# Two-layer graph network: edge activations held on the chip, odd node tiles computed again in the last stage

### What does this kernel compute?

```python
h = relu(layernorm(x))
msg = relu(concat(h[src], h[dst], w) @ W1 + b1) @ W2 + b2
agg = segment_max(msg, dst)                       # 0 without an edge
x = x + relu(concat(h, agg) @ U1 + c1) @ U2 + c2
h = relu(layernorm(x))
g = (h @ W)                                       # all nodes
agg = segment_sum(g[src] * norm, dst) + g / deg + bias
a = where(agg >= 0, agg, 0.01 * agg)
mean, var = a.mean(0), a.var(0)                   # over 50000 nodes
x = x + (a - mean) * rsqrt(var + 1e-5) * gamma + beta
```

### What does the change do?

Stage 2: edge activations stay in SBUF for all 49 steps (`acte`), of the node activations only the even tile's is stored, for all 49 steps; the odd tile's is used for the statistics and dropped. The leaky ReLU is the maximum of `psum + bias` and `0.01*psum + 0.01*bias`, where VectorE reads the first from PSUM and ScalarE makes the second. The multiplication by W comes before the one by the degree factor, and the edge work comes first in the step. Stage 3: the odd tile's activation is computed again from its input rows and the saved layer-norm coefficients `ln_t` (four transposes, one matmul by W, leaky ReLU); the index columns of the scatter are copied by VectorE. Stage 1: the bias `b2` is folded into `c1` (`c1e`), so the scan reads the messages from PSUM, and both node tiles of a step use one PSUM bank for `u1a`.

Cut to its core:

```diff
--- before.py
+++ after.py
...
+            dve.wait_ge(s_c1e, 1)
+            v.tensor_tensor(c1e[:, :], bank[1][:, 1:2], c1c[:, :], ALU.add).then_inc(s_c1e, 1)
...
+                    wait(dve, a_nb1, i + 1)
+                    v.tensor_copy(ln_t[:, cols(i, 3 * J)], rs1[k % 2][:, 2 * J:5 * J]).then_inc(a_ln, 1)
...
-                    wait(dve, a_ms, i + 1)
+                    wait(dve, a_msg, i + 1)
...
-                        scan[k % 2][:, :], keepb[k][:, :], ms[k % 2][:, :],
+                        scan[k % 2][:, :], keepb[k][:, :], BM[:, :],
...
-                    s.activation(zr[k % 2][:, :], BZ[:, :], ACT.Relu, bias=c1c[:, :]).then_inc(a_zr, 1)
+                    s.activation(zr[k % 2][:, :], BZ[:, :], ACT.Relu, bias=c1e[:, :]).then_inc(a_zr, 1)
...
-                    s.activation(zn[2 * (k % 2) + d][:, :], (BN, BM)[d][:, :], ACT.Relu, bias=c1c[:, :]).then_inc(a_nzn, 1)
-                def message_bias(i, k, h):
-                    wait(act, a_msg, i + 1)
-                    wait(act, a_scan, i - 1)
-                    s.activation(ms[k % 2][:, :], BM[:, :], ACT.Identity, bias=b2c[:, :]).then_inc(a_ms, 1)
+                    s.activation(zn[2 * (k % 2) + d][:, :], BN[:, :], ACT.Relu, bias=c1c[:, :]).then_inc(a_nzn, 1)
...
-                    if there(back(1, i, k, h)[0]):
-                        message_bias(*back(1, i, k, h))
...
-                        node_hidden(*back(1, i, k, h)[:2], 1)
...
                         s.activation(ze[k2][:, :], BZ[:, :], ACT.Relu, bias=b1c[:, :]).then_inc(a_ze, 1)
+                    if there(back(1, i, k, h)[0]):
+                        node_hidden(*back(1, i, k, h)[:2], 1)
...
-                    if d == 0:
-                        wait(pe, a_nzn, 2 * i - 1)
-                    else:
-                        wait(pe, a_ms, i + 1)
-                    mm((BN, BM)[d][:, :], u1a[:, :], tn[d][:, :], start=True, stop=True).then_inc(a_npre, 1)
+                    wait(pe, a_nzn, 2 * i + d)
+                    mm(BN[:, :], u1a[:, :], tn[d][:, :], start=True, stop=True).then_inc(a_npre, 1)
...
-                        for d in range(2):
-                            node_pre(i - 1, d)
+                        node_pre(i - 1, 0)
...
+                    if there(back(1, i, k, h)[0]):
+                        node_pre(i - 1, 1)
+                    if there(i):
...
-                        wait(pe, a_nzn, 2 * i)
+                        wait(pe, a_scan, i)
...
+                mm(bank[1][:, 1:2], u1b[:, :], b2c[:, :], start=True, stop=True).then_inc(s_c1e, 1)
...
-        spare = xn + xe + x1n
-        kept = spare + [sb(f"kept{n}", [P, G]) for n in range(3 * KEPT - len(spare))]
...
+        acte_loop = sb("acte", [P, LOOP_END * G])
+        acte_rest = [sb(f"acte{n}", [P, G]) for n in range(EG - LOOP_END)]
+        def acte(i):
+            if not isinstance(i, int):
+                return acte_loop[:, bass.ds(i * G, G)]
+            return acte_loop[:, i * G:(i + 1) * G] if i < LOOP_END else acte_rest[i - LOOP_END][:, :]
...
+        zm = [sb(f"zm{n}", [P, G]) for n in range(2)]
+        def node_act(k, d):
+            return zn[k] if d == 0 else zm[k % 2]
...
-                    wait(dve, b_scan, i + 1)
-                    wait(dve, b_w, i - 1)
-                    v.tensor_tensor(ze[k % 2][:, :], scan[k % 2][:, :], hd[k][:, :], ALU.mult).then_inc(b_wd, 1)
...
+                    wait(dve, b_w, i + 1)
+                    wait(dve, b_act, i)
+                    v.tensor_tensor(BE[:, :], BW[:, :], hd[k][:, :], ALU.mult).then_inc(b_wd, 1)
+                def leaky(to, of, of_slope):
+                    return v.scalar_tensor_tensor(out=to, in0=of[:, :], scalar=biasc[:, :], in1=of_slope[:, :],
+                                                  op0=ALU.add, op1=ALU.max)
...
-                        leaky(nodes[d], hn[2 * k2 + d]).then_inc(b_nact, 1)
...
+                        if d == 0:
+                            wait(dve, b_an[k], 16 * h)
+                        leaky(node_act(k, d)[:, :], BN[d], hn[2 * (k % 2) + d]).then_inc(b_nact, 1)
...
+                def edge_activation(i, k, h):
                     wait(dve, b_we, i + 1)
-                    if not kept_tile(i, 2):
-                        wait(dve, b_ae[k2], 16 * fill2(k, h))
-                    leaky(edges, ms[k2]).then_inc(b_act, 1)
+                    leaky(acte(i), BE, ms[k % 2]).then_inc(b_act, 1)
...
                     if there(back(2, i, k, h)[0]):
+                        edge_activation(*back(2, i, k, h))
                         node_activation(*back(2, i, k, h))
                     if there(back(1, i, k, h)[0]):
                         degree_step(*back(1, i, k, h))
                     if there(back(2, i, k, h)[0]):
-                        activation(*back(2, i, k, h))
+                        all_statistics(*back(2, i, k, h))
...
                 def edge_bias(i, k, h):
-                    wait(act, b_w, i + 1)
+                    wait(act, b_wd, i + 1)
                     wait(act, b_act, i - 1)
-                    s.activation(ms[k % 2][:, :], BW[:, :], ACT.Identity, bias=biasc[:, :]).then_inc(b_we, 1)
...
-                    for d in range(2):
-                        k4 = 2 * (k % 2) + d
-                        wait(act, b_nact, 2 * i + d + 1)
-                        act.dma_start(block_rows(act_d, 2 * i + d), zn[k4][:, :]).then_inc(b_an[k4], 16)
+                    s.activation(ms[k % 2][:, :], BE[:, :], ACT.Identity, bias=biasc_slope[:, :],
+                                 scale=SLOPE).then_inc(b_we, 1)
...
+                def store_nodes(i, k, h):
+                    wait(act, b_nact, 2 * i + 1)
+                    act.dma_start(block_rows(act_d, i), zn[k][:, :]).then_inc(b_an[k], 16)
                 def step(i, k, h):
+                    if there(back(3, i, k, h)[0]):
+                        store_nodes(*back(3, i, k, h))
                     if there(i):
                         source_rows(i, k, h)
+                    if there(back(2, i, k, h)[0]):
+                        edge_bias(*back(2, i, k, h))
...
-                    if there(back(2, i, k, h)[0]):
-                        edge_bias(*back(2, i, k, h))
...
                             s.activation(hn[2 * (b[1] % 2) + d][:, :], BN[d][:, :], ACT.Identity,
-                                         bias=biasc[:, :]).then_inc(b_nb, 1)
-                    if there(back(2, i, k, h)[0]) and not kept_tile(back(2, i, k, h)[0], 0):
-                        store_nodes(*back(2, i, k, h))
-                        store_edges(*back(2, i, k, h))
-                steps(act, EG, step, 4, KEPT)
-                for i in range(EG, EG + 2):
+                                         bias=biasc_slope[:, :], scale=SLOPE).then_inc(b_nb, 1)
...
                 def times_w(i, k, h):
-                    wait(pe, b_wd, i + 1)
-                    wait(pe, b_we, i)
-                    mm(BW[:, :], wg[:, :], ze[k % 2][:, :], start=True, stop=True).then_inc(b_w, 1)
+                    wait(pe, b_scan, i + 1)
+                    wait(pe, b_wd, i)
+                    mm(BW[:, :], wg[:, :], scan[k % 2][:, :], start=True, stop=True).then_inc(b_w, 1)
...
                         node_transposes(*back(1, i, k, h))
+                        times_w(*back(1, i, k, h))
                     if there(i):
                         edge_rows(i, k, h)
                     if there(back(1, i, k, h)[0]):
                         for d in range(2):
                             wait(pe, b_nrelu, 2 * (i - 1) + d + 1)
-                            wait(pe, b_nb, 2 * (i - 1) + d - 1)
+                            wait(pe, b_nact, 2 * (i - 1) + d - 1)
                             mm(BN[d][:, :], wg[:, :], tn[d][:, :], start=True, stop=True).then_inc(b_nw, 1)
-                        times_w(*back(1, i, k, h))
...
+        BT, BM, BY = bank[0], bank[1], [bank[2:4], bank[4:6], bank[6:8]]
+        ox = [[xg[k][:, 0:G] for k in range(4)], [xg[k][:, G:2 * G] for k in range(4)], [he[k][:, :] for k in range(4)]]
+        oa = hd
+        hr = h1n[0:2]
+        ua = ms
+        oy = [keepb[0:2], ze, scan]
+        oo = [zn, keepb[2:4] + h1n[2:4], hn]
+        ln = [sb(f"ln{n}", [P, 3 * J]) for n in range(2)]
...
                 def scatter(i, k, h):
-                    hold(g, o_put[k], 64 * h)
-                    g.tensor_copy(put_idx[k][:, :], put_t[:, cols(i, J)]).then_inc(o_pi, 1)
                     hold(g, o_pi, i + 1)
-                    hold(g, o_sum, 3 * i + 3)
+                    hold(g, o_sum[2], i + 1)
                     with g.If(late > 0):
                         g.dma_start(block_rows(acte_d, i), hn[k][:, :]).then_inc(o_keep, 16)
                         hold(g, o_keep, 16 * i + 16)
-                    for d in range(2):
-                        hold(g, o_st[2 * (k % 2) + d], 16 * fill2(k, h) + 16)
+                    hold(g, o_st[k], 32 * h + 32)
                     for j in range(J):
...
```

(173 more changed lines are left out.)

104 lines of the change are left out of this document (33 added, 71 removed).

### Where does the old version spend its time?

The page is one execution under the profiler, slowest core; times in us unless marked ns, Lnnn a source line. Parts: engine busy times, 40 slices in busy tenths (PEclk is TensorE's granted clock), DMA queues, the critical chain, the costliest instruction groups (busy, mean ns, idle before and its releaser), DMA issues. The chain is left out here.

```text
span 1528.5 us, 25079 instructions
## 1 busy us (share of the span) xinstructions
PE 1106.5 (72%) x4920; PEld 698.5 (46%) x4920; DVE 994.1 (65%) x2571; ACT 866.3 (57%) x1767; POOL 1050.2 (69%) x1041
## 2 busy tenths in 40 slices
PE   1399888988889888889887188888897465444440
PEld 0255545545555455454554165556665333333330
DVE  3579777778678677787777188888898432322230
ACT  0278777777677676777777155555555443333320
POOL 2657777777777777777774577777884366665665
PEclk9999999999999998999999599999999555555555
DMA  2346655655656655656554499999994999998761
GB/s 70 114 148 202 193 185 184 204 179 194 198 178 191 200 186 180 204 191 212 179 200 165 153 349 369 368 370 374 371 306 144 366 404 405 366 340 298 234 205 43
DMA packets 202024, 359.93 MB, mean 235 GB/s; under 512 B 36189, under 2 KB 40480, under 8 KB 201978
## 3 DMA queue, kind: packets, MB, share of 16 engines
q1 hardware_dynamic: 117603, 209.61, 39.9%
q10 hardware_dynamic: 53014, 93.32, 16.0%
q0 software_dynamic: 31360, 56.51, 12.6%
HBM read 209.56 MB, written 157.51 MB: 240 GB/s over the span
## 5 line engine op out<-in xcount | busy, mean ns | idle before, releaser
L302 POOL DMA_INDIRECT xg<-in_x,get_idx x392 | 415.9, 1061 | 156.8 <-issue 111.3
L1098 POOL DMA_INDIRECT xg<-h_d,get_idx x196 | 235.9, 1203 | 80.9 <-issue 71.4
L1325 POOL DMA_INDIRECT out_x<-hn,put_idx x196 | 190.7, 973 | 133.1 <-issue 101.4
L684 POOL DMA_INDIRECT h_d<-he,put_idx x196 | 196.0, 1000 | 80.5 <-issue 51.3
L287 DVE BATCH_NORM_STATS2 st<-xg 128x6 f32<-128x256 f32 x196 | 69.6, 417 | 142.9 <-DMA xg<-in_x,get_idx 142.9
L927 ACT ACTIVATE hn<-xn,nb,rs 128x128 f32<-128x128 f32 x392 | 160.5, 485 | 0.6 <-DVE nb L837 0.6
L895 ACT ACTIVATE h1n<-x1n,nb,rs 128x128 f32<-128x128 f32 x392 | 155.7, 481 | 1.7 <-DVE nb L768 1.7
L1397 DVE TENSOR_TENSOR hn<-bank,xg 128x512 f32<-128x512 f32 x49 | 33.9, 691 | 188.2 <-DMA out_x<-hn,put_idx 180.4
L1266 PE MATMUL bank<-ident,xg 128*128 128x128 f32 x392 | 81.1, 289 | 75.3 <-ACT xg L1213 75.3
L994 PE MATMUL bank<-u,zn 128*128 128x128 f32 x784 | 134.7, 324 | 0.0
L994 PEld LDWEIGHTS bank<-u,zn 128*128 128x128 f32 x784 | 114.1, 224 | 26.6 <-issue 26.6
(11 more groups left out here) (206 smaller groups left out, 2623.4 us busy)
## 6 DMA issues: line engine op xcount, KB each, us to landing
xn<-in_x SPq DMA_DIRECT2D x98, 256.0 KB, 2.9
x_d<-x1n SPq DMA_DIRECT2D x98, 256.0 KB
h_d<-h1n ACTq DMA_DIRECT2D x98, 256.0 KB, 2.0
h1n<-h_d SPq DMA_DIRECT2D x98, 256.0 KB, 5.5
out_x<-zn ACTq DMA_DIRECT2D x98, 256.0 KB, 5.3
act_d<-zn ACTq DMA_DIRECT2D x72, 256.0 KB, 4.9
keepb<-pen_d SPq DMA_DIRECT2D x49, 256.0 KB, 4.9
xe_d<-xe SPq DMA_DIRECT2D x49, 256.0 KB, 4.1
```

The costliest lines, as they stand in the source:

```text
L302: g.indirect_dma_start(out=xg[k][:, j * D:(j + 1) * D], out_offset=None, in_=x[:, :], in_offset=bass.IndirectOffsetOnAxis(ap=get_idx[k][:, ...
L684: g.indirect_dma_start(out=h_d[:, :], in_=he[k][:, j * D:(j + 1) * D], out_offset=bass.IndirectOffsetOnAxis(ap=put_idx[k][:, j:j + 1], axi ...
L1098: g.indirect_dma_start(out=xg[k][:, j * D:(j + 1) * D], out_offset=None, in_=h_d[:, :], in_offset=bass.IndirectOffsetOnAxis(ap=get_idx[k][ ...
L1325: g.indirect_dma_start(out=out[:, :], in_=hn[k][:, j * D:(j + 1) * D], out_offset=bass.IndirectOffsetOnAxis(ap=put_idx[k][:, j:j + 1], axi ...
```

### What were the times without the change?

| | |
|---|---|
| median of 3 runs | 1529.5 us (1526.14 to 1532.17) |
| the profiled execution | 1530.11 us, its span 1528.5 us |
| TensorE busy, mean granted clock | 1106.5 us (72%), 0.847 |
| VectorE busy | 994.1 us (65%) |
| ScalarE busy | 866.3 us (57%) |
| GpSimd busy | 1050.2 us (69%) |
| DMA | 359.93 MB, mean 235 GB/s |

### What was predicted before the run?

The prediction took GpSimd's stream of indirect DMAs to bound the kernel: 1529.5 us, minus 20 in stage 2, minus 20 in stage 3, plus 5 for recomputation, gives about 1495 us, range 1452 to 1555.

### Did it help?

The kernel now needs 4.4% less time.

The changed kernel takes 1462.7 us (median of four runs, 1460.9 to 1466.0), the kernel before 1530.8 us (a fourth run beside the three): ratio 0.9555, 95% interval 0.9531 to 0.9580, so 68 us or 4.5% less. The spans of the two profiled executions, 1528.5 and 1461.2 us, differ by 67.3 us.

A forecast was written before the change was run, and what follows sets the result against it.

The forecast's parts named there:

- GpSimd's indirect DMAs bound the kernel: All stages: GpSimd's indirect DMAs fill 849 us in stage 1, 317 us in stage 2, 324 of about 348 us in stage 3.
- No gain in stage 1, since the change takes nothing from GpSimd's stream: Stage 1: GpSimd's two groups take nearly the whole stage and keep all their work, so no gain.
- Stage 2 gives 20 us: Stage 2: with 59 tile stores removed, a step falls from 6.4 to about 6.0 us, minus 20 us.
- The 366 GB/s that the forecast took for the DMA engines' limit: Stage 2: the DMA engines are saturated at 366 GB/s; the 15.5 MB of stores removed equal 42 us at that rate.
- Stage 3: GpSimd's step goes from 6.6 to 6.2 us, 20 us: Stage 3: GpSimd loses its copy and two of five waits a step and meets less DMA congestion; minus 20 us.
- 5 us lost to the recomputation: Stage 3: recomputation takes 6.2 us of TensorE a step at half clock, just fitting; some waits, 5 us of gains lost.
- The way to the other side: TensorE stays at half clock and a step takes 7.9 us: Stage 3: TensorE, at half clock, also waits for ScalarE; step 1.3 us longer, kernel near 1573 us; slower by over 0.5%: 0.23.

### Why was the prediction right in its direction and too small in its size?

The forecast was 1495 us, 35 us less, in a range of 1452 to 1555 us. Measured were 1462.7 us, 68 us less. The time lies in the range and the sign is right, but the sum has half of the gain, and its parts fit worse than the sum does. It is partly luck that the sum is no further off: 20 us forecast for stage 2 did not come, and 15 us for which the forecast had nothing came in stage 1.

**The main cause of the gain is one small thing in stage 3: VectorE now copies the index columns of the scatter, and GpSimd's stream of scatters no longer stops once a step.** In the kernel before, GpSimd issued four scatters (4 x (0.97 + 0.30) = 5.1 us), then copied 4 columns of indices (0.2 us) and sat 1.3 us before the next scatter: 6.34 us a step. With the copy on VectorE a step took 5.17 us. Moving the copy alone, with nothing else changed, brought the kernel from 1534.8 to 1485.8 us, 49 of the 68 us; with the copy alone put back on GpSimd, the changed kernel took 1520.4 us, 53 us more by the ratios to the kernel before (0.9902 and 0.9555). Why the idle time behind a copy of 0.2 us is 1.3 us, the profile does not tell.

Point by point:

- *GpSimd's indirect DMAs bound the kernel.* Right for stages 1 and 3. For stage 2 it misled: the gathers there became 41 us shorter (235.9 to 195.2 us in all) and the stage did not, as other engines kept the same pace.
- *No gain in stage 1, since the change takes nothing from GpSimd's stream.* Wrong: 15.2 us. The change takes no instruction from the stream, but it takes away what lengthened some. In the kernel before, VectorE's scan read both inputs from SBUF, and a gather that GpSimd began meanwhile took up to 2 us and not 1.0; with the scan reading the messages from PSUM the mean gather fell from 1061 to 1009 ns. With ScalarE copying the messages to SBUF again and the scan reading that copy, the changed kernel took 1489.7 us and its gathers a mean of 1072 ns; with the same copy made and waited for, but the scan reading PSUM, it took 1466.5 us and they 1010 ns. Those 23 us are more than the 15.2 us that stage 1 gained, so its other edits may have cost a few; no run isolates them. The sign was in the page before: the gathers' mean, 1061 ns, stood 60 ns above the 0.99 to 1.00 us that most of them took in its timeline. The Trainium skill, "SBUF — State Buffer", section "Who interferes with whom", says that a VectorE instruction with two SBUF inputs contends with a GpSimd instruction that reads SBUF, and one with at most one SBUF input, outside the 2-port perf modes, does not. The two runs agree: a gather takes its index column from SBUF, and its mean was 1072 ns beside the scan with two SBUF inputs and 1010 ns beside the scan with one. The same section reports that a `tensor_tensor` did not stall DMA in a probe, and infers that descriptor generation needs the write interface of the shared pair, which it leaves free. In stage 2 of the kernel before, all 43 gathers (880 to 1160 us) that overlapped `ze<-scan,hd`, a `tensor_tensor` of two SBUF inputs, took over 1.1 us. All of them began while that one or the leaky ReLU ahead of it, with two SBUF inputs as well, was running, and 42 were held over 0.2 us beyond the end of the leaky ReLU, so by the `tensor_tensor` too; the measurement decides.
- *Stage 2 gives 20 us.* Wrong: it gave none (323.7 and 324.4 us). The forecast saw that VectorE and TensorE were close behind, and still took 0.4 us off each step. They were not behind but level: VectorE was busy 155 us of 180 before and 160 after, since its leaky ReLU takes 0.74 us where it took 0.68, and TensorE waits for its scan. With the statistics taken over an eighth of the node rows, 0.9 us less work for VectorE a step, stage 2 of the changed kernel took 22 us less, while the DMA engines moved 314 GB/s and not 291. So the 15.5 MB fewer stores and 41 us less of gathers were relief for engines that the changed kernel did not wait for; which of the level engines set the step before the change, no run isolates. The 366 GB/s that the forecast took for the DMA engines' limit was none: stage 3 of the same kernel moved 404.
- *Stage 3: GpSimd's step goes from 6.6 to 6.2 us, 20 us.* The mechanism was named (GpSimd loses its copy and two waits) and the size was a third of the measured: 61 us from the first scatter on. This is the term that cost the forecast most. It took the saving, 0.4 us a step, from no row; measured were 6.49 - 5.17 = 1.3 us in the first 36 steps. The trace of the kernel before had most of it: a scatter takes 0.97 us, the gap to the next 0.3 us, so four make 5.1 us, and over 1.2 us of the step had to be something else, which was the copy and the gap behind it. (The 6.6 us were a little high: they spread over the steps 19.1 us that GpSimd waited before the first scatter.) Adding two tile loads to each of the first 36 steps of the changed kernel cost 15 to 22 us, so the removed loads do count, but mostly after the gap was gone: with the copy left on GpSimd, the changed kernel was 6.5 us quicker than the one before from the first scatter on.
- *5 us lost to the recomputation.* Of that kind there is a loss of 8.4 us, at the start: the first scatter comes 28.0 us after the stage begins, not 19.6. By the code, the odd tile is added a step later and stored after one more, and the scatter waits for that store; no run isolates this. Once under way the recomputation cost nothing that shows: there is no gap over 0.32 us between GpSimd's scatters.
- *The way to the other side: TensorE stays at half clock and a step takes 7.9 us.* It did not happen. The granted clock in stage 3 was 0.95 from 1200 to 1300 us, where the kernel before had 0.53. TensorE then was busy 67 us of 100 with a third more transposes and a matmul, and a step took 5.17 us.

Fewer DMA bytes in stage 3, which is what most of the diff is made for, account for 15 to 22 us there; without the two side items (the index copy, the scan from PSUM) the rest of the change is worth next to nothing, by subtraction: with the index copy back on GpSimd the changed kernel was 14 us quicker than the one before, and stage 1 alone, 12.6 us quicker in that trace, accounts for nearly all of it. No run has that rest alone.

### What carries over to other kernels?

Divide a busy engine's step into its instructions and the gaps between them before estimating what a change to it saves: here 1.2 us of 6.3 was one tiny copy and the idle time behind it, and 0.30 us was the gap that all others had. Where GpSimd's stream of indirect DMAs sets the pace, let another engine prepare the indices, and give VectorE's long instructions at most one SBUF input. When several limits lie within some per cent of each other, relieving one (bytes, gathers) gives only the distance to the next; ask which remains, and what it will have to do besides.

### What did the hardware show that was not expected?

- GpSimd's indirect DMA instruction is held up by what VectorE does. Timeline of the kernel before, in stage 2:

```profile
1009.55 0.99 POOL L1098 DMA_INDIRECT xg<-h_d,get_idx  x1 [1.40 <-issue]
1009.62 1.27 DVE L1139 SCALAR_TENSOR_TENSOR zn<-hn 128x512 f32<-128x512 f32 x2
1010.81 0.69 DVE L1136 TENSOR_TENSOR ze<-scan,hd 128x512 f32<-128x512 f32 x1
1010.86 1.51 POOL L1098 DMA_INDIRECT xg<-h_d,get_idx  x1 [0.30 <-issue]
```

  The second leaky ReLU (`zn<-hn`, both inputs in SBUF) ended at 1010.89 us and the `tensor_tensor` behind it, with two SBUF inputs too, at 1011.50. The gather that began at 1010.86, while they ran, took 1.51 us, 0.52 more than the one before it, which had begun ahead of them. In the changed kernel, where every such instruction reads one input from PSUM, the longest of the 196 gathers of stage 2 took 1.05 us (2.54 before).
- A mean busy share of the DMA engines near 1.0 did not mean that they were at their limit. The changed kernel shows 0.99 at 339 GB/s in stage 3; with two more loads a step the same engines moved 401 GB/s at 1.05.
- The TensorE clock in stage 3 went with TensorE's work more than with the kernel's pace: with the index copies moved alone, TensorE busy 107 us of 180, it stayed at 0.51, though a step took about a microsecond less; with the recomputation it was 0.95, and still 0.85 where the copy was put back on GpSimd and a step took 6.3 us.
